# Alignment stage: statistics first, normalisation on two engines, separate banks for keys and values

### What is the reference?

```python
def _align_one(small, large):           # context (77 rows), layernorm(x) (256 rows)
    D = _pairwise_euclidean(small, large)
    R = _dtw_cost(D)                    # D[i,j] + min(up, left, diagonal)
    i_idx, j_idx, valid = _backtrack(R, T_small, T_large)
    contrib = small[i_idx] * valid[:, None].astype(small.dtype)
    return jnp.zeros((T_large, d)).at[j_idx].add(contrib)

x = x + jnp.tanh(g_xattn[0]) * _L0_xattn_ref(ctx_1024, _layernorm(x))   # alignment
x = x + jnp.tanh(g_ffn[0]) * _L0_ffn_ref(_layernorm(x), ...)            # quantised FFN
x = x + jnp.tanh(g_xattn[1]) * _L1_xattn_ref(_layernorm(x), ctx_1024, ...)
x = x + jnp.tanh(g_ffn[1]) * _L1_ffn_ref(_layernorm(x), ...)            # 8 experts, top 2
```

### What was edited?

The order of work, engines and buffers of `align` change; the arithmetic does not. The context is loaded from ACT's DMA queue, and a Sqrt is issued at ACT's start. DVE issues all statistics ahead of most other work, and normalises tiles 0 and 1 of a pair while ACT normalises tiles 2 and 3. ACT takes the context's eight norms in one go. Keys go to TensorE's output banks 0 to 3 in turn, values to banks 6 and 7, and the keys' transposes to bank 4 alone; the turned context has a buffer for each batch. Keys of the first four batches are turned between the projections of the last four. The choice of steps for the second last group of 16 rows becomes a part of its own.

```diff
-    kvT = arena.take(P, 2 * KD * S).rearrange("p (u k s) -> p u k s", u=2, k=KD)
+    kvT = arena.take(P, B * KD * S).rearrange("p (b k s) -> p b k s", b=B, k=KD)
...
-            load_x(0)
-            sp.dma_start(m.ctx, a["ctx_1024"].rearrange("b s d -> s b d")).then_inc(s_ctx, 16)
-            for u in range(1, PAIRS_B):
+            for u in range(PAIRS_B):
                 load_x(u)
...
         def _(act):
+            act.dma_start(m.ctx, a["ctx_1024"].rearrange("b s d -> s b d")).then_inc(s_ctx, 16)
...
+            act.wait_ge(s_mg, 1)
+            act.activation(sqjunk[:, 0:1], magic, ACT.Sqrt).then_inc(s_tbl, 1)
+            act.wait_ge(s_tbl, 1)
+
+            def norms():
+                act.wait_ge(s_ctx, 16)
+                for b in range(B):
...
-                for n in range(4):
+                for n in range(2, 4):
...
-            norms(0)
+            norms()
             normalise(0)
-            norms(1)
             normalise(1)
             keep_turned(0)
-            norms(2)
             normalise(2)
             keep_turned(1)
             roots(0)
-            norms(3)
             normalise(3)
...
-                kp = m.bank(0, 2)[0:S, :, 0:INNER // 2]
+                kp = m.bank(2 * (b % 2), 2)[0:S, :, 0:INNER // 2]
...
-                                   m.bank(2 + n)[0:S, 0, 0:INNER // 2].rearrange("p (h e) -> p h e", e=DH),
+                                   m.bank(6 + n)[0:S, 0, 0:INNER // 2].rearrange("p (h e) -> p h e", e=DH),
...
-            for g in range(B // KG):
-                b0, b1 = g * KG, (g + 1) * KG
-                context(b0)
-                keep_context(b0)
-                for b in range(b0, b1):
-                    if b + 1 < b1:
-                        context(b + 1)
-                    keep_raw(b)
-                    if b + 1 < b1:
-                        keep_context(b + 1)
...
+            context(0)
+            context(1)
+            keep_context(0)
+
+            def values(b):
+                if b + 2 < B:
+                    context(b + 2)
+                if b + 1 < B:
+                    keep_context(b + 1)
+                keep_raw(b)
+
+            for b in range(KG):
+                values(b)
+            for b in range(KG):
+                spread(b)
+                values(b + KG)
+                keep_keys(b)
+            for b in range(KG, B):
+                spread(b)
+                keep_keys(b)
...
+            turn_kv(0)
+            for b in range(B):
+                if b + 1 < B:
+                    turn_kv(b + 1)
+                project(b)
+                if b >= KG:
+                    turn_keys(b - KG)
+            for b in range(KG, B):
+                turn_keys(b)
...
+            def normalise(u):
+                dve.wait_ge(s_r, u + 1)
+                if u >= 2:
+                    dve.wait_ge(s_xT, 2 * u - 3)
+                for n in range(2):
+                    t = 4 * u + n
+                    dve.tensor_scalar(xn[:, u % 2, n, :], m.x[:, t, :], mv[:, t, 0:1], rstd[:, t:t + 1],
+                                      ALU.subtract, ALU.mult).then_inc(s_xn[0], 1)
+
             statistics(0)
             statistics(1)
-            for u in range(PAIRS_B):
+            normalise(0)
+            statistics(2)
+            normalise(1)
+            statistics(3)
+            squared(0)
+            normalise(2)
+            corrected(0)
+            squared(1)
+            normalise(3)
+            corrected(1)
+            for u in range(2, PAIRS_B):
                 squared(u)
-                if u + 2 < PAIRS_B:
-                    statistics(u + 2)
                 corrected(u)
...
-            choose(0, LAST, P, 0)
-            choose(LAST, SLOTS_F, LROWS * B, 5)
-            dve.wait_ge(s_F, 10)
+            choose(0, LAST - 1, P, 0)
+            choose(LAST - 1, LAST, P, 5)
+            choose(LAST, SLOTS_F, LROWS * B, 10)
+            dve.wait_ge(s_F, 15)
```

More of the change, by code:

```diff
@@ L194, in align @@
     s_st, s_mv, s_v1, s_r, s_neg, s_nb, s_aa = map(sem, "stats mv var_eps rstd negmean shift norm2".split())
-    s_xn, s_xT, s_cT, s_cTc, s_xTc, s_xsq = map(sem, "xn xT cT cTcopy xTcopy xsq".split())
-    s_D, s_a, s_sq, s_p2, s_y, s_gap, s_fix, s_dr = map(
-        sem, "distp dist2 sqrt sqrt2 slope gap correction drow".split())
+    s_xn = [sem(f"xn{n}") for n in range(2)]
+    s_xT, s_cT, s_cTc, s_xTc, s_xsq = map(sem, "xT cT cTcopy xTcopy xsq".split())
+    s_D, s_a, s_sq, s_p2, s_fix, s_dr = map(
+        sem, "distp dist2 sqrt sqrt2 correction drow".split())
     s_pad, s_distA, s_distB = map(sem, "st_pad ld_dist ld_dist_last".split())
@@ L208, in align @@
     s_ab, s_tot, s_ws, s_wr, s_wq, s_wT, s_wTc = map(sem, "wabs wtotal wscale wround wq wT wTcopy".split())
-    s_mg, s_col, s_colc, s_wks, s_wkm, s_wkc = map(sem, "magic affineT affinec wksum wkmean wkc".split())
+    s_mg, s_tbl, s_col, s_colc, s_wks, s_wkm, s_wkc = map(sem, "magic table affineT affinec wksum wkmean wkc".split())
     s_kvn, s_kvTp, s_kvTc, s_k, s_kr, s_kss = map(sem, "kvn kvT kvTcopy k kraw kssq".split())
@@ L386, in normalise @@
                     act.wait_ge(s_xT, 2 * u - 2)
-                for n in range(4):
+                for n in range(2, 4):
                     t = 4 * u + n
                     act.activation(xn[:, u % 2, n, :], m.x[:, t, :], ACT.Identity, bias=shift[:, t:t + 1],
-                                   scale=rstd[:, t:t + 1]).then_inc(s_xn, 1)
+                                   scale=rstd[:, t:t + 1]).then_inc(s_xn[1], 1)
             def keep_turned(u):
@@ L472, in keep_context @@
                 act.wait_ge(s_colc, 1)
-                if b >= 2:
-                    act.wait_ge(s_v, b - 1)
                 for k in range(KD):
-                    act.activation(kvT[:, b % 2, k, :], m.bank(5)[:, 0, k * S:(k + 1) * S], ACT.Identity,
+                    act.activation(kvT[:, b, k, :], m.bank(5)[:, 0, k * S:(k + 1) * S], ACT.Identity,
                                    bias=columns[:, 2 * PAIRS + KD + k:2 * PAIRS + KD + k + 1],
@@ L507, in keep_keys @@
                 for i in range(PAIRS):
-                    act.activation(m.kT[:, i, b, :], m.bank(4 + 2 * (b % 2))[:, 0, i * S:(i + 1) * S], ACT.Identity,
+                    act.activation(m.kT[:, i, b, :], m.bank(4)[:, 0, i * S:(i + 1) * S], ACT.Identity,
                                    bias=columns[:, PAIRS + i:PAIRS + i + 1], scale=columns[:, i:i + 1])\
                        .then_inc(s_kTc, 1)
-            for g in range(B // KG):
-                b0, b1 = g * KG, (g + 1) * KG
-                context(b0)
-                keep_context(b0)
-                for b in range(b0, b1):
-                    if b + 1 < b1:
-                        context(b + 1)
-                    keep_raw(b)
-                    if b + 1 < b1:
-                        keep_context(b + 1)
[L522 to L526, removed]
+            context(0)
[16 more added lines that the diff above has]
+                keep_keys(b)
             for dst, src in zip(ffn_vectors(m), (a["L0_ffn_b1"], a["L0_ffn_ln2_g"], a["L0_ffn_ln2_b"],
@@ L557, in turn_rows @@
                     for h in range(2):
-                        pe.wait_ge(s_xn, 4 * u + 2 * n + h + 1)
+                        pe.wait_ge(s_xn[n], 2 * u + h + 1)
                         for k in range(KD):
@@ L628, in project @@
                 pe.wait_ge(s_wkc, KD)
-                for w, bank, done, free in ((wk, 0, s_k, s_kss), (wv, 2, s_v, s_vc)):
-                    if b:
-                        pe.wait_ge(free, b if free is s_kss else 2 * b)
+                pe.wait_ge(s_wTc, 4)
+                for w, bank, done, free in ((wk, 2 * (b % 2), s_k, s_kss), (wv, 6, s_v, s_vc)):
+                    if w is wk and b >= 2:
+                        pe.wait_ge(free, b - 1)
+                    if w is wv and b:
+                        pe.wait_ge(free, 2 * b)
                     for n in range(2):
                         for k in range(KD):
-                            mm = pe.matmul(m.bank(bank + n)[0:S, 0, 0:INNER // 2], kvT[:, b % 2, k, :],
+                            mm = pe.matmul(m.bank(bank + n)[0:S, 0, 0:INNER // 2], kvT[:, b, k, :],
                                            w[:, k, n * INNER // 2:(n + 1) * INNER // 2],
@@ L641, in turn_keys @@
                 pe.wait_ge(s_kr, b + 1)
[L642 to L645, removed]
+                pe.wait_ge(s_kTc, PAIRS * b)
                 for i in range(PAIRS):
-                    mm = pe.matmul(m.bank(4 + 2 * (b % 2))[:, 0, i * S:(i + 1) * S],
+                    mm = pe.matmul(m.bank(4)[:, 0, i * S:(i + 1) * S],
                                    kraw[:, b % KG, i * P:(i + 1) * P], scaled[:, b % 2, :], start=True, stop=True)
                 mm.then_inc(s_kTp, 1)
[L651 to L659, removed]
+            turn_kv(0)
[7 more added lines that the diff above has]
+                turn_keys(b)
             pe.wait_ge(s_hop, S)
@@ L694, in squared @@
```

(17 more changed lines are left out.)

### What does the profiler show before the change?

One profiled execution on the slowest core, in us unless ns is written; L12 is line 12 of the kernel. 1 busy time (PEld: TensorE's weight loads), 2 busy tenths in 40 slices (PEclk: granted clock), 3 DMA queues, 4 the chain that ended last, 5 costly groups with the idle time before them and its releaser, 6 DMA issues. The chain is left out here.

```text
span 930.8 us, 14696 instructions
## 1 busy us (share of the span) xinstructions
PE 701.5 (75%) x4182; PEld 569.8 (61%) x4183; DVE 571.6 (61%) x1541; ACT 301.0 (32%) x521; POOL 312.6 (34%) x442
## 2 busy tenths in 40 slices
PE   4435778455546444999999999229999999999993
PEld 2223344212322222788888888128999999999992
DVE  1369989599999876777777764643334333343331
ACT  4466455366676651333333333000000000000000
POOL 3310000166676643222122110132444444444431
PEclk9775979556565557999999999658999999999997
DMA  6041320500000001000000000765666666566744
GB/s 217 16 115 27 51 36 2 203 0 1 0 0 0 1 0 48 1 24 24 18 18 23 24 18 24 235 231 164 189 172 172 181 190 188 171 175 184 203 117 107
DMA packets 62844, 83.01 MB, mean 89 GB/s; under 512 B 25945, under 2 KB 49705, under 8 KB 62601
## 3 DMA queue, kind: packets, MB, share of 16 engines
q1 hardware_dynamic: 53193, 66.52, 22.6%
q0 software_dynamic: 8448, 13.91, 7.5%
q10 hardware_dynamic: 1152, 1.97, 0.6%
HBM read 71.03 MB, written 13.46 MB: 91 GB/s over the span
## 5 line engine op out<-in xcount | busy, mean ns | idle before, releaser
L1897 PEld LDWEIGHTS banks<-arena,early 128*128 128x128 f32 x1248 | 147.5, 194 | 4.4 <-issue 2.5
L1897 PE MATMUL banks<-arena,early 128*128 128x128 f32 x1248 | 147.9, 277 | 1.9 <-DVE arena L1931 1.3
L1909 PE MATMUL banks<-late,arena 128*128 x624 | 141.2, 379 | 0.8 <-DVE arena L1939 0.8
L1909 PEld LDWEIGHTS banks<-late,arena 128*128 128x128 f32 x624 | 115.5, 190 | 15.3 <-issue 1.2
L1931 DVE TENSOR_TENSOR arena<-banks,arena 128x1024 f32<-128x1024 f32 x39 | 47.8, 1225 | 114.1 <-PE banks L1897 114.1
L1871 ACT ACTIVATE arena<-banks 128x256 f32<-128x256 f32 x39 | 15.0, 384 | 291.1 <-PE banks L1887 291.1
L1859 POOL DMA_INDIRECT sum_dram<-arena x39 | 62.1, 1591 | 27.9 <-POOL arena L1857 27.9
L1939 DVE TENSOR_TENSOR arena<-banks,keep 128x256 f32<-128x256 f32 x39 | 16.6, 425 | 70.0 <-PE banks L1909 70.0
L1850 POOL DMA_INDIRECT arena<-y_dram,arena x39 | 49.2, 1261 | 27.8 <-POOL arena L1848 27.8
L634 PE MATMUL banks<-late,arena 128*77 128x384 f32 x128 | 47.3, 527 | 10.2 <-ACT arena L476 10.2
L1361 PE MATMUL banks<-late,arena 128*128 128x384 f32 x128 | 47.2, 514 | 1.2 <-DVE arena L1499 0.6
(11 more groups left out here) (293 smaller groups left out, 1441.4 us busy)
## 6 DMA issues: line engine op xcount, KB each, us to landing
early<-in_L_ffn_W_dram SPq DMA_DIRECT2D x39, 1024.0 KB, 6.3
late<-in_L_ffn_W_dram SPq DMA_DIRECT2D x8, 1024.0 KB, 11.9
sum_dram<-keep SPq DMA_DIRECT2D x17, 128.0 KB
keep<-in_x_dram SPq DMA_DIRECT2D x4, 512.0 KB, 9.8
arena<-in_L_ffn_w_dram POOLq DMA_DIRECT2D x2, 1024.0 KB, 7.0
y_dram<-keep SPq DMA_DIRECT2D x16, 128.0 KB, 1.7
out_dram<-sum_dram SPq DMA_DIRECT2D x4, 512.0 KB, 5.9
keep<-in_L_ffn_b_dram SPq DMA_DIRECT2D x1, 1024.0 KB, 4.7
```

The costliest lines, as they stand in the source:

```text
L1897: mm = pe.matmul(h_ps[:, j, :], w1[p][:, k, j * P:(j + 1) * P], xT[:, k * P:(k + 1) * P], start=(k == 0), stop=(k == KD - 1))
L1909: mm = pe.matmul(m.bank(5)[:, 0, 0:D], hT[p][:, k * P:(k + 1) * P], w2[:, bass.ds(of[2], 1), k, :].rearrange("p e d -> p (e d)"), start=(k ...
```

### How long did it take before?

| | |
|---|---|
| median of 3 runs | 932.07 us (931.24 to 933.59) |
| profiled execution, its own time | 932.61 us |
| span in the profile | 930.8 us |
| TensorE / DVE / ACT / GpSimd busy in the span | 701.5 / 571.6 / 301.0 / 312.6 us |
| TensorE busy, 0 to 66 us of the span, granted clock | 30.74 us, 0.85 |
| TensorE busy, 66 to 115 us, granted clock | 29.07 us, 0.75 |
| TensorE busy, 115 to 168 us, granted clock | 41.83 us, 0.78 |
| DVE busy, same three stretches | 24.16, 48.19, 47.25 us |
| ACT busy, same three stretches | 34.23, 28.27, 30.98 us |

### Faster or slower?

New time over old: 0.9778, so faster.

The changed kernel takes 911.49 us (910.13 to 912.48) against 931.79 us of the kernel before, a ratio of 0.9778 (95% interval 0.9758 to 0.9797). The profiled execution took 910.13 us, its span 908.4 us. The time lies inside the range, 4 us under the point.

A forecast was written before the change was run, and what follows sets the result against it. Two chains were taken to bound the changed part, DVE's scan and trace (168.3 us) and ACT's keys (168.6 us). Savings of 12 + 1 + 3.5 = 16.5 us, all on the path, gave 915.5 us, range 907 to 923.

The forecast's parts named there:

- The keys' part: ACT's keys, started 12 us earlier and about 10 us shorter, end near 147 us, before the trace; FFN wait 3.5 us less.
- the path's copy and the change of stage: Between trace and FFN: some 2.5 us of the 5.93 us wait were expected to remain for these.
- The smaller term: After the scan: choosing without the second last group saves about 1 us of the 1.65 us wait.
- The term that was too small: Pair distances ahead of the scan: last pair's squaring, at 55.56 us, comes 12 us earlier, so the scan starts near 54 us.
- statistics and scale: Pairs' turns ahead of the scan: about 4 us of this detour goes from each of two turns.
- halved normalising: Pairs' turns ahead of the scan: half of ACT's 2.07 us of normalising goes from each of two turns.
- little more: Pairs' turns ahead of the scan: the later turns also shorten slightly; no size given.
- The way to the other side: Single banks lock ACT and TensorE in step; keys take over 100 us, end after 169: about 935 us; slower given 0.02.

### Why was the prediction right, and which term it had too small?

**The main cause.** Of the 22.4 us between the two traces, 16.45 are the scan's earlier start, and the order of the statistics gave most of them. DVE takes its list in order, and the statistics of pairs 2 and 3 stood in it behind the squared distances of pairs 0 and 1. TensorE's and ACT's lists, also in order, had pair 2's transposes and normalising ahead of pair 1's distances and copies, which need nothing of pair 2. So each pair waited for the next one's statistics. With the statistics moved ahead and nothing else, the kernel before took 917.24 us against 933.09 us in the same set of runs, and its scan, which waits for the last pair's distances, started at 50.59 us instead of 65.78. With them moved back in the changed kernel, it took 923.97 us (0.9916 of its own runs of before) instead of 911.49 us (0.9778), and the scan started at 61.23 us instead of 49.33. So of the 16.45 us by which the scan came earlier, this order is worth 15.2 if it is changed first and 11.9 if it is changed last.

**The keys' part.** The prediction said that ACT's keys, shortened and started earlier, would end ahead of the trace and have the FFN's vectors loaded in time. They ended at 143.9 us (forecast 147) with the trace ending at 150.9 us (forecast 155). That step was right; of the 24.6 us by which the keys ended earlier, 16.3 are the earlier start (12 forecast) and 8.3 the shorter stretch (10 forecast). With the new front and the old keys the FFN waited 6.75 us after the trace and the kernel took 917.74 us; with the new keys alone the wait was 1.01 us and the kernel took 929.32 us. Against 933.09 us before, that is 15.4 and 3.8 us; both together took off 20.3 us (931.79 to 911.49). The term was put at 3.5 us and measured 4.92: the path's copy and the change of stage take 1.01 us, not the 2.5 us allowed for.

**The smaller term.** About 1 us was forecast for choosing without the second last group, and the stretch from the first scan step to the end of the trace is 1.01 us shorter. The wait of 1.65 us is gone; DVE has five more instructions, as the choice is now in three parts.

**The term that was too small.** The prediction put the last pair's squaring 12 us earlier; it came 16.36 us earlier (55.56 to 39.20). The sum took 4 us of statistics and scale and 1 us of halved normalising off each of two turns, 10 us; the other 2 can only stand for the "little more" that it gave the later turns. The two turns lost 7.59 and 7.02 us, the later turn nothing (4.28 us both times), and pair 0 came 1.75 us earlier, which the sum did not have. This term came out 4.4 us larger and the wait behind the trace 1.4 us; that the time is only 4 us under the point is the 2 us between the traces and the medians.

- The halved normalising adds almost nothing to the moved statistics. With statistics ahead and ACT normalising all four tiles, the turns were 6.54 and 6.73 us against 6.46 and 6.39 us: halves, early Sqrt and norms in one go are together worth 0.1 to 0.3 us a turn once the statistics are early. ACT then normalised pair 2 from 20.18 to 22.24 us, while TensorE was at pair 0's distances; for pair 3 TensorE still waited 1.20 us for it. With the statistics late the same edits shortened the turns from 14.05 and 13.41 to 12.69 and 11.60 us, so the 1 us a turn of the sum is real only where the statistics stay late.
- What was missed is what the late scale drags behind it. With statistics late in the changed kernel, a turn takes 12.69 us, 6.23 more than with them early. Of that, 3.6 us (10.11 against 6.46) remain when TensorE is kept at work by extra transposes and ACT's copies and roots stand ahead of its normalising. These 3.6 us are the statistics and the scale, as forecast: from the squaring to DVE's normalising it is 4.74 us instead of 1.27. The other 2.6 us (1.5 us in the second turn) have two causes that end within 1 us of each other: TensorE, idle for 5 us, does the first distances at half its clock, and ACT comes late to the copies and roots. With TensorE kept at work alone the turns stayed at 12.33 and 11.59 us (from 12.69 and 11.60), though in the second the distances ran at full speed; with both undone the turns were 10.11 us. How the 2.6 us divide is not shown, as ACT's list was never changed alone. Moving the statistics ahead ends both at once.

The clock shows in stretches of the trace. The kernel before, then the changed kernel, the stretch of pair 2's transposes and pair 1's first distances (columns: stretch, length, busy time and count of TensorE, its weight loads, DVE, ACT, GpSimd, granted clock, DMA share, GB/s):

```profile
29.50:35.30 5.80, 5.51 (x16) 3.24 (x17) 0.00 (x0) 5.74 (x11) 0.00 (x0) 0.50 0.00 0
```
```profile
22.10:28.40 6.30, 4.67 (x30) 3.40 (x28) 4.03 (x8) 4.89 (x10) 3.06 (x6) 1.00 0.69 229
```

The granted clock is 0.50 in the first, after TensorE had done 0.26 us of work in the 5.7 us before, and 1.00 in the second. That is 1.2 and 2.4 GHz. The Trainium skill, "TensorE: Matmul & The Clock Gate", section "Part 1: The HAM clock gate", says that the clock has these two levels and goes by how busy the engine has been; the traces agree.

**The way to the other side.** The prediction's rival, single banks that lock ACT and TensorE in step so that keys take over 100 us, did not come. From the first normalised context to the last key it took 77 us (66.6 to 143.9 us) against 86 us before (83.0 to 168.6 us). ACT and TensorE do alternate in the last four keys, off the path.

### What carries over to other kernels?

When engines work lists in order, look for an instruction that waits for a later tile's input while an earlier tile's work stands behind it, on every engine of the chain; here moving the statistics up DVE's list gave 15 us, and once that was done all other edits to the front together gave 1.3 us at most. When two chains end together, count the gain of one as the smaller of it and what the other leaves, and look at what the later chain issues last: here a load of small vectors behind the keys cost 5 us. Here a wait of 5 us also left TensorE at half its clock for the first work behind it; price the clock only where nothing else ends at the same time.

### What did the runs show of the hardware that was not expected?

- **The last four keys are slower than before, mainly because TensorE and ACT take turns.** ACT makes each key's scaled identity (L499) only after the copies of the key before, and TensorE waits for it; with one bank for the turned keys TensorE would have to wait for those copies anyway. Which of the two alone would be enough is not shown. The granted clock is 0.50 from 126 to 143 us. TensorE's timeline:

```profile
128.87 2.84 PE L649 MATMUL banks<-arena 77*128 77x77 f32 x12 [2.27 <-ACT arena L499]
133.98 2.84 PE L649 MATMUL banks<-arena 77*128 77x77 f32 x12 [2.27 <-ACT arena L499]
```

  A key takes 5.1 us, against 2.9 us before with two banks (four keys in 11.7 us). The idle 2.27 us are the larger part; the clock was low before too (0.57 from 157 to 169 us, 2.3 us of TensorE's time a key against 2.84). It costs nothing here, with 7 us between the last key and the end of the trace.
- **A stage that was not touched ran at another clock.** With the new front and old keys the FFN started 17.9 us earlier, yet the span fell by 14.5 us only; with the new keys alone, 5.7 and 3.6 us. The start of the attention, in the same code, is one place where it went:

```profile
357.00:381.50 24.50, 17.18 (x75) 12.33 (x76) 14.74 (x27) 5.55 (x8) 5.40 (x12) 0.87 0.00 0
```
```profile
351.00:380.00 29.00, 21.60 (x80) 14.68 (x81) 15.31 (x27) 5.81 (x9) 5.92 (x13) 0.74 0.00 1
```

  From the attention's first projection to its first product with the values pass 24.2 us at a granted clock of 0.87 in the kernel before, and 28.2 us at 0.74 with the new keys alone. Why the clock came up later there is open. The executions of the kernel before alone spread from 930.6 to 935.7 us, with a mean granted clock between 0.834 and 0.844, so one trace of each kernel cannot say that the change ahead is the reason.
- **The context's own queue brought the context earlier; that it held back the rows of x is not shown.** The first use of the context came at 8.4 to 8.6 us in the five traces with that queue and at 9.9 to 10.2 us in the three without. The first statistics on x started at 7.5 to 8.2 us with it and at 5.9, 7.5 and 8.5 us without.
- **A small store waited behind a load that another engine had issued.** In the kernel with late statistics, extra transposes and ACT's list turned round, a store of 154 KB from SyncE's queue was answered by its load after 5.65 us while 1.5 MB of weights from GpSimd's queue were on their way, against 2.25 us with none. The Trainium skill, "DMA: Bandwidth & Descriptors", section "Issuing engines are not separate DMA queues", says that transfers from all issuing engines share the same 16 DMA engines; these times agree.
